# Small stages of an attention kernel: from a shared PSUM bank and VectorE to the spare columns of the score banks, ScalarE and GpSimd

## The diff under test

All changes are in the multi-head layers. (1) Bank 2 of M holds maxima only, and every step has one whole and one half. (2) A small stage, now called a rider, is written into columns 384 to 511 of the score banks S, ahead of the scores of its step: two blocks of 128 columns (banks 0 and 1) before the first pair, the third (bank 2) before the second; K and Q are made in three blocks instead of one product of 384 columns. A denominator or row rider is one narrow piece. (3) ScalarE copies the rider out in two parts, one behind each exponential, into one of three `stage` buffers (the transposed input goes to xT; K and Q get scale and bias on the way). (4) GpSimd multiplies by the reciprocals, adds the residual and adds the bias of V; it splits K and Q as before. VectorE keeps the reciprocal, from a copy in SBUF. (5) The scores of the following step wait until the rider is copied. (6) The items of round 0 go through the four S banks in turn. Only lines that matter are shown; removed lines of the scheduling are cut.

```diff
-    DEN_STEP, WIDEN_STEP, Y_STEP, TR_STEP = 2, 4, 6, 14
-    ITEM_STEPS = (8, 10, 16)
+    DEN_STEP, WIDEN_STEP, Y_STEP, TR_STEP = 2, 5, 8, 14
+    ITEM_STEPS = (6, 10, 16)
...
-    for n in range(N):
-        for kt in range(T):
-            row = [("A", take("A"))]
-            if small:
-                row.append(small)
-                if N * NU - len(todo) < target + AHEAD:
-                    row += [("A", take("A")), ("B", take("B"))]
...
+    def rider(n, kt):
         if kt == DEN_STEP and n:
             return "den", n - 1
         if kt == WIDEN_STEP and n:
             return "wide", n - 1
         if kt == Y_STEP and n and n % GROUPS == 0:
             return "y", n - 1
+        if kt == TR_STEP and n + 1 < N:
+            return "rows", n + 1
         if item_at(n, kt):
             return "item", item_at(n, kt)
+
+    RIDERS = [("item", (0, *i)) for i in ITEMS] + [("rows", 0)]
+    RIDERS += [rider(n, kt) for n in range(N) for kt in range(T) if rider(n, kt)]
+    RIDERS += [("den", N - 1), ("wide", N - 1), ("y", N - 1)]
+
+    def is_staged(user):
+        return user[0] in ("wide", "y") or user[0] == "item" and user[1][1] != "X"
+
+
+
+    PARTS_LEFT, STAGE_NO, n_parts, n_stages = {}, {}, 0, 0
+    for user in RIDERS:
+        n_parts += 1 if user[0] in ("den", "rows") or user[1] in [(0, *i) for i in ITEMS] else 2
+        PARTS_LEFT[user] = n_parts
+        if is_staged(user):
+            STAGE_NO[user] = n_stages
+            n_stages += 1
...
-        WHOLES = 3
-        unsplit = sb("unsplit", [P, WHOLES, QC], F32)
+        STAGES = 3
+        stage = sb("stage", [P, STAGES, QC], F32)
...
-        Z = M[:, 2, :]
+        RIDE = QC
...
# GpSimd
+            def normalise(m):
+                user = "wide", m
+                pool.wait_ge(*left(user))
+                nc.gpsimd.tensor_tensor(o_norm[:, m % GROUPS, :], o_sb[:], stage[:, STAGE_NO[user] % STAGES, :],
+                                        ALU.mult).then_inc(stage_used, 1)
+
+            def residual(m):
+                user = "y", m
+                r, qc, _ = place(m)
+                b = r % NB
+                x_chunk = X[:, b * T + qc * QT:b * T + (qc + 1) * QT, :].rearrange("p t c -> p (t c)")
+                pool.wait_ge(*left(user))
+                nc.gpsimd.tensor_tensor(x_chunk, stage[:, STAGE_NO[user] % STAGES, :], x_chunk, ALU.add).then_inc(x_updated, 1)
+                pool.wait_ge(x_updated, (m + 1) // GROUPS)
+                pool.sem_inc(stage_used, 1)
...
+            def values(r, c):
+                layer, user = r // NB, ("item", (r, "V", c))
+                pool.wait_ge(*left(user))
+                for t in range(QT):
+                    ins_ = nc.gpsimd.tensor_tensor(
+                        v[:, r % 2, c * QT + t, :, 0:DH],
+                        stage[:, STAGE_NO[user] % STAGES, t * C:(t + 1) * C].rearrange("p (h d) -> p h d", h=HEADS),
+                        bv[:, layer, :].rearrange("p (h d) -> p h d", h=HEADS), ALU.add)
+                ins_.then_inc(stage_used, 1)
...
# ScalarE
-            def copy_rows(m):
-                act.wait_ge(rows_ready, m + 1)
-                if m:
-                    act.wait_ge(rows_placed, m * 16 * NPART * 2)
-                nc.scalar.copy(neg_rows[:], Z[0:NPART * COMBOS, 0:P]).then_inc(rows_copied, 1)
-
-            copy_rows(0)
+            def take_narrow(kind, m):
+
+                if kind == "rows":
+                    if m:
+                        act.wait_ge(rows_placed, m * 16 * NPART * 2)
+                    nc.scalar.copy(neg_rows[:], S[0:NPART * COMBOS, 0, RIDE:RIDE + P]).then_inc(rider_left, 1)
+                if kind == "den":
+                    if m:
+                        act.wait_ge(inv_ready, m)
+                    nc.scalar.copy(den_sb[:], S[:, 0, RIDE:RIDE + COMBOS]).then_inc(rider_left, 1)
+
+            def take(user, ride, of):
+
+                kind, what = user
+                if is_staged(user):
+                    out = stage[:, STAGE_NO[user] % STAGES, ride]
+                    if STAGE_NO[user] >= STAGES:
+                        act.wait_ge(stage_used, STAGE_NO[user] - STAGES + 1)
+                if kind == "item" and what[1] == "X":
+                    r, _, c = what
+                    out = xT[:, c * QC + ride.start:c * QC + ride.stop]
+                if kind == "item" and what[1] in "KQ":
+                    layer, which = what[0] // NB, "QK".index(what[1])
+                    ins_ = nc.scalar.activation(out, of, ACT.Identity, bias=head_bias[:, layer, which:which + 1],
+                                                scale=head_scale[:, layer, which:which + 1])
+                elif kind == "item" and what[1] == "X" and NORMED[what[0] // NB]:
+                    layer = what[0] // NB
+                    ins_ = nc.scalar.activation(out, of, ACT.Identity, bias=cols[:, layer, 3:4], scale=cols[:, layer, 2:3])
+                else:
+                    ins_ = nc.scalar.copy(out, of)
+                ins_.then_inc(rider_left, 1)
+
+            def take_part(user, part):
+                if user[0] in ("den", "rows"):
+                    if part == 0:
+                        take_narrow(*user)
+                elif part == 0:
+                    take(user, slice(0, 2 * P), S[:, 0:2, RIDE:RIDE + P])
+                else:
+                    take(user, slice(2 * P, 3 * P), S[:, 2, RIDE:RIDE + P])
+
+            act.wait_ge(scales_set, 1)
+            for i, item in enumerate(ITEMS):
+                act.wait_ge(item_ready, i + 1)
+                take(("item", (0, *item)), slice(0, QC), S[:, i % 4, 0:QC])
+            act.wait_ge(rows_ready, 1)
+            take_narrow("rows", 0)
             for n in range(N):
                 for kt in range(T):
-                    exp_tile(n, kt, 0)
-                    if kt == TR_STEP and n + 1 < N:
-                        copy_rows(n + 1)
-                    exp_tile(n, kt, 1)
+                    for hp in range(2):
+                        exp_tile(n, kt, hp)
+                        if rider(n, kt):
+                            take_part(rider(n, kt), hp)
                     if kt == 0 and n:
                         copy_out(n - 1)
             copy_out(N - 1)
+            for n_last, user in enumerate((("den", N - 1), ("wide", N - 1), ("y", N - 1))):
+                for part in range(2):
+                    if part == 0:
+                        act.wait_ge(last_ready, n_last + 1)
+                    take_part(user, part)
...
# VectorE
             def invert(n):
-                dve.wait_ge(den_ready, n + 1)
-                nc.vector.reciprocal(den_inv[:], Z[:, 0:COMBOS]).then_inc(inv_ready, 1)
-
-            def normalise(n):
-                dve.wait_ge(wide_ready, n + 1)
-                nc.vector.tensor_tensor(o_norm[:, n % GROUPS, :], o_sb[:], Z[:, 0:QC], ALU.mult).then_inc(norm_done, 1)
-
-            def residual(n):
-                r, qc, _ = place(n)
-                b = r % NB
-                dve.wait_ge(y_ready, (n + 1) // GROUPS)
-                x_chunk = X[:, b * T + qc * QT:b * T + (qc + 1) * QT, :]
-                nc.vector.tensor_tensor(x_chunk, Z[:, 0:QC].rearrange("p (t c) -> p t c", c=C), x_chunk,
-                                        ALU.add).then_inc(x_updated, 1)
+                dve.wait_ge(*left(("den", n)))
+                nc.vector.reciprocal(den_inv[:], den_sb[:]).then_inc(inv_ready, 1)
...
-                    for i, (kind, what) in enumerate(WORK[n, kt]):
-                        piece(kind, what)
-                        if i == 0 and kt == FINISH_STEP + 1 and n + 1 < N:
-                            max_finish(n + 1)
-                    if not WORK[n, kt] and kt == FINISH_STEP + 1 and n + 1 < N:
+                    s = PRE_STEPS + n * T + kt
+                    if s < N * T:
+                        max_whole(s)
+                    if kt == FINISH_STEP + 1 and n + 1 < N:
                         max_finish(n + 1)
+                    if kt == DEN_STEP + 1 and n:
+                        invert(n - 1)
+                    if s < N * T:
+                        max_half(s)
...
# TensorE
             def scores(n, kt, hp):
                 r, qc, g = place(n)
                 if n * TILES + 2 * kt + hp >= 2:
                     pe.wait_ge(exp_done, n * TILES + 2 * kt + hp - 1)
+                ahead = rider(n, kt - 1) if kt else None
+                if ahead:
+                    pe.wait_ge(*left(ahead))
+                elif (n, kt) == (0, 0):
+                    pe.wait_ge(*left(("rows", 0)))
+                if rider(n, kt):
+                    ride(rider(n, kt), hp)
                 for e in range(2):
                     rows = slice(e * HALF, e * HALF + SROWS)
                     mm = nc.tensor.matmul(S[:, 2 * hp + e, 0:QC], ks[rows, r % 2, 2 * g + hp, kt * P:(kt + 1) * P],
...
+            def ride(user, part):
+
+
+                kind, what = user
+                if kind in ("den", "rows"):
```

(208 more changed lines are left out.)

99 lines of the change are left out of this document (19 added, 80 removed).

## The computation

```python
def _L0_conv_ref(x, Wqkv, bqkv, Wo, bo):
    xf = x.reshape(B, L, C)
    qkv = jnp.einsum('blc,cd->bld', xf, Wqkv) + bqkv
    q, k, v = jnp.split(qkv, 3, axis=-1)          # each reshaped to (B, L, 8, 16)
    scores = jnp.einsum('bqhd,bkhd->bhqk', q, k) / jnp.sqrt(jnp.asarray(dh, x.dtype))
    attn = jax.nn.softmax(scores, axis=-1)
    attn_out = jnp.einsum('bhqk,bkhd->bqhd', attn, v).reshape(B, L, C)
    return (xf + jnp.einsum('blc,cd->bld', attn_out, Wo) + bo).reshape(B, H, W, C)
# the second layer is the same on a layer-normed x (mean and variance over the channels, scale and bias)
```

## The kernel as it stood

| | before |
|---|---|
| median of 3 runs | 5186.5 us |
| the profiled execution | 5187.36 us, span 5185.6 us |
| TensorE busy | 4921.5 us (95%) |
| VectorE busy | 4089.4 us (79%) |
| ScalarE busy | 3334.6 us (64%) |
| GpSimd busy | 531.1 us (10%) |
| mean granted TensorE clock | 0.994 |

### Its profile

One profiled execution on the slowest core, in us unless ns is written; L12 is line 12 of the kernel. 1 busy time (PEld: TensorE's weight loads), 2 busy tenths in 40 slices (PEclk: granted clock), 3 DMA queues, 4 the chain that ended last, 5 costly groups with the idle time before them and its releaser, 6 DMA issues. The chain is left out here.

```text
span 5185.6 us, 90841 instructions
## 1 busy us (share of the span) xinstructions
PE 4921.5 (95%) x36096; PEld 1985.6 (38%) x36096; DVE 4089.4 (79%) x5804; ACT 3334.6 (64%) x4562; POOL 531.1 (10%) x970
## 2 busy tenths in 40 slices
PE   4999999999999999999999999999699999999998
PEld 1223233322322323232332233222366666666665
DVE  4999998999999999999999999997355555555554
ACT  0777877777777777777777777878344444444443
POOL 3010001001001101100110110000110111011000
PEclk9999999999999999999999999999899999999999
DMA  3001000100100100010010001000000000000001
GB/s 69 1 1 29 2 1 15 15 1 8 22 1 1 22 8 1 12 18 2 1 24 6 2 15 15 1 2 1 7 1 1 1 1 1 1 1 1 1 1 37
DMA packets 49164, 45.64 MB, mean 9 GB/s; under 512 B 13410, under 2 KB 43364, under 8 KB 48740
## 3 DMA queue, kind: packets, MB, share of 16 engines
q1 hardware_dynamic: 48740, 39.83, 4.5%
HBM read 6.17 MB, written 4.72 MB: 2 GB/s over the span
## 5 line engine op out<-in xcount | busy, mean ns | idle before, releaser
L460 ACT ACTIVATE probs<-S 128x768 f32<-128x768 f32 x3456 | 2668.1, 810 | 818.1 <-PE S L702 798.8
L497 DVE TENSOR_REDUCE max_part<-M 128x2 f32<-128x1024 f32 (+1 forms) x1862 | 2266.1, 1217 | 198.0 <-PE M L665 194.5
L712 PE MATMUL O<-probs,v 128*32 128x384 f32 x13824 | 1475.4, 499 | 0.6 <-ACT probs L460 0.5
L665 PE MATMUL M<-ks,qs 48*128 48x512 f16 (+1 forms) x5760 | 1279.4, 366 | 107.7 <-DVE max_part L497 72.9
L507 DVE TENSOR_REDUCE max_part<-M 128x1 f32<-128x512 f32 (+1 forms) x1460 | 993.8, 681 | 51.7 <-PE M L665 51.7
L702 PE MATMUL S<-qs,ks 50*128 50x384 f16 x6912 | 988.6, 327 | 2.6 <-ACT probs L460 2.3
L665 PEld LDWEIGHTS M<-ks,qs 48*128 48x128 f16 x5760 | 320.6, 93 | 1472.8 <-DVE max_part L497 942.0
L1119 DVE TENSOR_REDUCE mxp<-S 128x2 f32<-128x1024 f32 (+1 forms) x432 | 400.4, 955 | 442.8 <-PE S L1281 432.5
L1300 PE MATMUL O<-prT,va 128*128 128x384 f32 x1728 | 685.7, 487 | 0.0
L1073 ACT COPY prT<-Tb 128x384 f32<-128x384 f32 x432 | 206.6, 478 | 603.4 <-PE Tb L1289 603.4
L702 PEld LDWEIGHTS S<-qs,ks 50*128 50x128 f16 x6912 | 347.0, 94 | 376.7 <-ACT probs L460 269.7
(11 more groups left out here) (130 smaller groups left out, 2039.8 us busy)
## 6 DMA issues: line engine op xcount, KB each, us to landing
ks<-k_part SPq DMA_DIRECT2D x192, 72.0 KB, 2.6
qs<-q_part SPq DMA_DIRECT2D x192, 72.0 KB, 2.7
qs<-neg_rows SPq DMA_DIRECT2D x384, 1.5 KB
out_dram<-X SPq DMA_DIRECT2D x4, 1152.0 KB, 10.2
wqkv<-in_L_conv_Wqkv_dram SPq DMA_DIRECT2D x1, 192.0 KB
wqkv<-in_L_conv_w_qkv_dram SPq DMA_DIRECT2D x1, 192.0 KB
wo<-in_L_conv_Wo_dram SPq DMA_DIRECT2D x8, 8.0 KB
wo<-in_L_conv_w_out_dram SPq DMA_DIRECT2D x8, 8.0 KB
```

The costliest lines, as they stand in the source:

```text
L460: nc.scalar.activation(probs[:, kt % 2, 2 * hp:2 * hp + 2, :], S[:, 2 * hp:2 * hp + 2, 0:QC], ACT.Exp, scale=UNLIFT).then_inc(exp_done, 1)
L497: nc.vector.tensor_reduce(out, of, axis=AX.X, op=ALU.max).then_inc(a_done, 1)
L665: yield nc.tensor.matmul(M[:, bank, w * keys:(w + 1) * keys], qs[rows, r % 2, g, qc, pair, t * P:(t + 1) * P], ks[rows, r % 2, 2 * g + pai ...
L712: mm = nc.tensor.matmul(O[j * HCOL:(j + 1) * HCOL, 0:QC], v[:, r % 2, kt, g * HG + j, :], probs[:, kt % 2, j, :], start=(kt == 0), stop=(k ...
```

## Expected

VectorE and TensorE were taken as nearly locked, VectorE's maxima setting plain steps. Excess over 1728 steps of 1.74 us falls from 558 to about 489 (439 for riders, some 50 small VectorE work), gaining 70: 5117 us, range 5010 to 5240.

## Measured

The edit cost 1.4% of the run time.

The kernel after takes 5258.93 us (median of 4 runs, 5256.85 to 5261.36) against 5186.53 us before: ratio 1.0139, 95% interval 1.0122 to 1.0157. It is slower by 72 us; the forecast was 5117.

The account below looks back on a forecast made before the run.

Parts of the forecast that it names:

- the plain step: Multi-head loop: 1.72 us between first pairs of maximum products, VectorE's whole (1.22) and half (0.68) maximum, with TensorE waiting for VectorE.
- VectorE's relief: Multi-head layers: items, scaling and residual leave VectorE, 189 us busy, part of it overlapped; some 50 us of small work remains.
- The wait: Step after a rider: first scores wait for the copy's second part, behind the second exponential; about 2.6 us instead of 1.74.
- The price of each stage: Loop: extra 1.0 us per transposed rider, 1.2 per projection, 1.7 per output projection, 0.6 per denominator, 0.15 per row: 439 us.
- TensorE's products: Small products in the loop: they stay, large ones 79, 78, 77, 52 and 39 us, and now stand ahead of the scores.
- The base: Loop before the change: 1728 steps from near 136 to near 3700 us, mean 2.06, about 558 us beyond plain steps of 1.74.
- The strongest way to slower: 310 full riders at 1.8 us each, no overlap: 558 us, loop about 3686, time near 5305; all slower outcomes 0.26.

## Review

### Why the prediction was wrong

**The direction.** Forecast were 5117 us, a gain of 70; the kernel takes 5258.9, a loss of 72. "The loop" is here the 1728 steps from the first exponential to the last. The main cause of its growth: a small stage's result now leaves its score banks in two copies on ScalarE, between and behind the two exponentials, and the next step's first scores waited for the last of the four. With the first score pair waiting only for the copy in its own two banks the loop got 59.5 us shorter; with plain copies instead of scaled ones (the scale and bias left out) 42.5; with both 99.0, from 3593.9 to 3494.9 us, more than the 86.4 us by which it had grown from 3507.5. That last kernel takes 5163.1 us against 5188.9 of the one before, but it also leaves out the scale and bias; with the earlier release alone, which leaves nothing out, the kernel takes 5201.5 us and stays slower than the one before by 0.25%.

**What bounds the kernel.** The prediction read the plain step rightly: 1.72 us, set by VectorE's two maxima. It then let VectorE's relief count in the steps with a small stage too. There VectorE's copies out of the shared bank were not what the step waited for: with them cut to 16 of 384 columns in the kernel before, VectorE had 127.6 us less to do, the loop took 3508.8 us against 3507.5, and VectorE only waited longer, 268.9 us before its large maxima instead of 169.8. The 189 us of work to be taken off VectorE were counted as a gain on top, and the part of it that was tried bought nothing by itself in the loop. What the new layout did win is TensorE's wait for VectorE's maxima, 82.0 us before and 13.4 after; cutting the copies had left it at 81.8, which leaves the new order of steps and banks as its source, though no run changed that alone. Waits for ScalarE's copies took its place: 94.0 us before score products instead of 2.6.

**The wait was named, and its chain taken too short.** The forecast had the next scores waiting for the second copy, 2.6 us from exponential to exponential plus the products. But it took the copies as 0.35 + 0.2 us, from a plain copy of 384 columns. Measured are 0.37 + 0.29 plain, and 0.56 + 0.47 with the scale and bias that K, Q and the normed input need: 1.03 instead of 0.55 us. For K and Q the interval was 2.83 us, and 2.47 once the copies were plain. The Trainium skill, on the page "ScalarE: Activation LUTs", under "What ACT_TABLE_LOAD costs", says that each per-partition pointer operand of an activation adds about 93 ns, so two add 186. The trace agrees: 559 - 367 = 192 ns for the larger part, 468 - 287 = 181 for the smaller.

**The price of each stage was too low.** This is the term of the sum that failed. It counts what a stage adds over steps of 1.74 us, in the interval ahead of it, which its products lengthen, and in its own, where the copies lie. Measured between exponentials: a projection to K or Q 1.9 us and one to V 1.5 (forecast 1.2 for both), a normed transposed input 1.6, one without a norm 1.3 and the spread reciprocals 1.5 (1.0 for all three), an output projection 1.9 (1.7), a denominator 0.7 (0.6), a row of maxima 0.25 (0.15). The steps concerned come to 571 us over 1.74 each, not 439; all others to 18 instead of 50. The forecast put the loop at 1.74 x 1728 + 489 = 3496 us; it took 3594, 98 more. The larger part of the error is the products ahead of the scores, 0.48 of the 0.71 us for K and Q. With 2.6 us for its own interval the forecast had 0.86 us for the wait, which left 0.14 for the products of a transposed stage and 0.34 for those of a projection. Measured are 0.54 and 0.82: the interval ahead is 2.28 and 2.56 us instead of 1.74. The own interval is 2.83 us with scaled copies and 2.47 with plain ones, on both sides of the 2.6. Even with all copies plain the steps concerned cost 530 us. That the kernel with both edits takes 3494.9 us in the loop, next to the forecast's 3496, is chance: the forecast did not assume the earlier release.

**TensorE's products did not stay.** The forecast said that they stay and only move ahead of the scores. TensorE's busy time in the loop rose by 76.3 us, from 3394.7 to 3471.0; the products of K and Q, in three blocks instead of one, took 100.1 us instead of 76.7. The interval ahead of a K or Q step, in which these products fall, went from 1.91 to 2.56 us.

**The base was too high.** The loop before was put at 3564 us, from counts of products; by its exponentials it is 3507.5, 57 less. 98 and 57 make 155, the swing between the forecast gain of 70 and the loop's loss of 86. Ahead of the loop 17.3 us were gained, which was not forecast; cutting VectorE's copies alone gave 13.2 there, and the four banks of the first round were not tried by themselves. Behind the loop 5.0 us were lost, a piece that was not pursued.

**The rival side.** The strongest way to slower was said to be full stages at 1.8 us each because copy, handover and products do not overlap. For K, Q and the output projections that is about what happened (1.9 us); the others stayed at 1.3 to 1.6, so that its 3686 us for the loop were 92 too many. All outcomes on the slower side together had been given 0.26. GpSimd kept up as forecast: TensorE waited 1.7 us for it before the output projections.

**What is not shown.** That VectorE's copies do not bound the steps with a small stage is shown; what does bound them in the kernel before is not, since TensorE's own products were made neither longer nor shorter. Nor did a run place the products elsewhere than ahead of the scores, so how much of the loss they would give back is open. The cost of K and Q in three blocks was not run by itself.

### What to carry to other kernels

Before work is moved off a busy engine, cut that work to a sliver in place and see whether the loop gets shorter; VectorE was busy 92% of the time (461 of 500 us), and cutting its small copies was worth nothing in the loop. Where spare columns of a bank in rotation are used for something else, the bank's release gets as late as the last copy out of it, and here all of the copy's length was on the path (0.36 of 0.37 us); release each bank by its own last reader. When a step's parts move to its neighbours, compare the sum over the neighbours and not the one interval: around a K or Q step it was 6.52 us before and 7.05 after, while the step's own interval hardly changed (2.85 and 2.83). The Trainium skill, "PSUM — Partial Sum Buffer", under "PSUM bank collisions raise a hardware error", says that an engine must not write a bank that another reads, even in other columns, and asks for semaphores by bank; no run here tries a collision, and a release of the first score banks after their own copy keeps that rule and took 59.5 us off the loop.

### What the runs showed beyond that

The two savings on one chain nearly add (59.5 + 42.5 against 99.0 us), although one moves a wait and the other shortens what is waited for. With the earlier release, ScalarE's second copy still holds back the next exponential and the second score pair (the idle 0.48 us before it). So the interval of a K or Q step fell from 2.83 to 2.19 us while the one behind rose from 1.66 to 2.14, and three quarters of the gain were gone; with plain copies as well the one behind is 1.79. And a VectorE tensor_scalar with two per-partition operands takes 285 ns for 16 columns against 667 for 384, so that a take cut to a twenty-fourth keeps 43% of its time.
